# Cross attention: three one-bank slots for half tiles of maxima and four score banks, in place of two two-bank slots and three score banks

## The edit

For the cross attention alone, the maxima are computed in half tiles of 128 x 512. Each goes into one of three slots of one bank, and has its own matmul, its own wait and its own reduction, whose result goes into `part`. Behind the last tile of a head one small reduction takes the minimum of the two (negated) halves for all eight tiles into `shift`, and the transpose waits for it. The bank saved is a fourth score bank. The self attention keeps its slots and banks.

```diff
--- before.py
+++ after.py
@@ -386,7 +386,8 @@
     HEADS = GROUPS * HPG
     RING = 4
     HALVES = 2
-    E_BANKS = 3
+    E_BANKS = 3 if causal else 4
+    SLOTS = 3
     READY = 5 if norm else 3
     EARLY = ((0, 1), (2, 3), (7,)) if causal else ((0,), (1,), (2,), (3,))
     LATE = ((6,), (5,), (4,)) if causal else ((4,), (5,), (6,), (7,))
@@ -462,7 +463,9 @@
             neg_half, minus = s.sb("neg_half", [P, 1]), s.sb("minus", [P, 1])
             den_sb = s.sb("den", [H, S])
             rden = s.sb("rden", [P, NC, H])
-        mx = [s.wide(f"mx{i}") for i in range(2)]
+        mx = [s.wide(f"mx{i}") for i in range(2)] if causal else [s.bank(f"mx{i}") for i in range(SLOTS)]
+        part = None if causal else [s.sb(f"part{i}", [P, NC, NS]) for i in range(2)]
+        combined = s.sem("combined")
         et = [s.bank(f"et{i}") for i in range(E_BANKS)]
         acc = s.bank("acc")
 
@@ -516,6 +519,13 @@
                 place[tile], number[tile], freed[tile] = (b % 2, e * HALF), len(number), last_in[b % 2]
             last_in[b % 2] = len(number)
 
+        halves = [(*tile, h) for group in mx_order() for tile in group for h in range(NS)]
+        half_number = {half: i for i, half in enumerate(halves)}
+
+        def half_scores(n, j, h):
+
+            return mx[half_number[n, j, h] % SLOTS][:, :]
+
         def scores(n, j, a, z):
 
             buffer, at = place[n, j]
@@ -656,6 +666,12 @@
                 for j in group if n < HEADS else ():
                     if j == EARLY[0][0]:
                         pe.wait_ge(qk_in[n % RING], 7 * 16 * (n // RING + 1))
+                    if not causal:
+                        for h in range(NS):
+                            wait(pe, mx_read, half_number[n, j, h] - SLOTS + 1)
+                            pe.matmul(half_scores(n, j, h), qst[n % RING][0:K_MAX, j * P:(j + 1) * P],
+                                      kst[n % RING][0:K_MAX, h * HALF:(h + 1) * HALF], start=True, stop=True).then_inc(mx_done, 1)
+                        continue
                     wait(pe, mx_read, freed[n, j])
                     for a, z in query_tile_blocks(j):
                         last = pe.matmul(scores(n, j, a, z), qst[n % RING][0:K_MAX, j * P:(j + 1) * P],
@@ -703,7 +719,10 @@
 
             def turn_max(n):
 
-                pe.wait_ge(mx_read, number[n, LATE[-1][-1]] + 1)
+                if causal:
+                    pe.wait_ge(mx_read, number[n, LATE[-1][-1]] + 1)
+                else:
+                    pe.wait_ge(combined, n + 1)
                 bank_free("row", n)
                 pe.transpose(turned(n), shift[n % 2][:, :], ident[:, :]).then_inc(turn_done, 1)
 
@@ -943,6 +962,15 @@
         def _(dve):
             def reduce_tiles(n, group):
                 for j in group if n < HEADS else ():
+                    if not causal:
+                        for h in range(NS):
+                            dve.wait_ge(mx_done, half_number[n, j, h] + 1)
+                            dve.tensor_reduce(part[n % 2][:, j, h:h + 1], half_scores(n, j, h), AX.X, ALU.max, negate=True)\
+                               .then_inc(mx_read, 1)
+                        if j == LATE[-1][-1]:
+                            dve.wait_ge(mx_read, half_number[n, j, NS - 1] + 1)
+                            dve.tensor_reduce(shift[n % 2][:, 0:NC], part[n % 2][:, :, :], AX.X, ALU.min).then_inc(combined, 1)
+                        continue
                     dve.wait_ge(mx_done, number[n, j] + 1)
                     out = shift[n % 2][:, j:j + 1]
                     if causal:
@@ -951,8 +979,6 @@
                         dve.tensor_tensor_reduce(out=scores(n, j, 0, end), in0=scores(n, j, 0, end),
                                                  in1=tri_sb[:, S - end:S], scale=-1.0, scalar=3e38, op0=ALU.add,
                                                  op1=ALU.min, accum_out=out).then_inc(mx_read, 1)
-                    else:
-                        dve.tensor_reduce(out, scores(n, j, 0, S), AX.X, ALU.max, negate=True).then_inc(mx_read, 1)
 
             def max_rows(n):
```

## The program it belongs to

```python
def _mha(x, kv, Wq, Wk, Wv, mask, causal):
    m = mask[:, None]
    Q = jnp.einsum('bsd,hdk->bhsk', x, Wq) * m
    K = jnp.einsum('bsd,hdk->bhsk', kv, Wk) * m
    V = jnp.einsum('bsd,hdk->bhsk', kv, Wv) * m
    energy = jnp.einsum('bhsk,bhtk->bhst', Q, K)
    S = energy.shape[-1]
    lengths = jnp.sum(energy[:, :, 0, :] != 0, axis=-1)
    cols = jnp.arange(S)
    energy = jnp.where(cols[None, None, None, :] >= lengths[:, :, None, None], -jnp.inf, energy)
    if causal:
        energy = jnp.where(cols[None, :] > cols[:, None], -jnp.inf, energy)
    dk = Wq.shape[-1]
    score = jax.nn.softmax(energy / jnp.sqrt(jnp.asarray(dk, energy.dtype)), axis=-1)
    out = jnp.einsum('bhst,bhtk->bhsk', score, V) * m
    B, H, Sx, dkk = out.shape
    return out.transpose(0, 2, 1, 3).reshape(B, Sx, H * dkk)
...
z = _mha(x, x, Wq1, Wk1, Wv1, mask0, causal=True)            # self attention
x1 = _layernorm(x + z, ln1_g, ln1_b)
...
z = _mha(x1, context, Wq2, Wk2, Wv2, mask1, causal=False)    # cross attention
x2 = _layernorm(x1 + z, ln2_g, ln2_b)
z = jnp.maximum(x2 @ fc1_w.T + fc1_b, 0.0) * mask0
z = (z @ fc2_w.T + fc2_b) * mask0
x = _layernorm(x2 + z, ln3_g, ln3_b)
...
scores = jnp.einsum('brd,bfd->brf', x, ctx)                  # last layer, one head
return x + jnp.einsum('brf,bfd->brd', jax.nn.softmax(scores, axis=-1), ctx)
```

## Where the time went without the edit

| what | value |
|---|---|
| median of three runs | 2903.47 us |
| the profiled execution's own time | 2902.5 us |
| its span in the profile | 2900.5 us |
| busy: TensorE, its weight loads | 2708.5 us (93%), 1976.4 us (68%) |
| busy: VectorE, ScalarE, GpSimd | 1813.8 (63%), 1313.8 (45%), 1583.2 us (55%) |
| 1400 to 1500 us (cross attention), busy TensorE, VectorE, ScalarE, GpSimd | 100.00, 70.29, 65.28, 87.90 us |
| the same stretch, granted TensorE clock | 1.00 |
| reductions of a tile of maxima (L955), 512 of 128 x 1024 | 590.2 us, mean 1210 ns |
| exponentials of the cross attention (L832), 1024 of 128 x 512 | 537.7 us, mean 601 ns |

### Profiler output for the unedited kernel

How to read it: one execution, slowest core, us unless ns; L and a number is a source line. 1 busy time by engine, 2 the same in 40 slices (tenths; PEclk the granted TensorE clock), 3 DMA queues, 4 the chain that set the end, 5 groups by cost and what they waited for, 6 DMA issues and landing times. The chain is left out here.

```text
span 2900.5 us, 53550 instructions
## 1 busy us (share of the span) xinstructions
PE 2708.5 (93%) x20504; PEld 1976.4 (68%) x20504; DVE 1813.8 (63%) x3076; ACT 1313.8 (45%) x2505; POOL 1583.2 (55%) x1452
## 2 busy tenths in 40 slices
PE   7999899999998899979999999999976997899999
PEld 6888677777776688856565665656645675777877
DVE  6443578777774666356777767677637886444443
ACT  1212355666564344226666666666642333222222
POOL 0000488888885554228888888888875775000000
PEclk9999899999999999979999999999987999899999
DMA  6554354444444667423223223222313331412211
GB/s 247 210 214 162 104 153 140 129 138 129 134 129 131 232 245 259 154 56 115 75 75 87 77 75 83 81 75 79 85 54 116 108 99 55 146 56 86 95 37 37
DMA packets 209790, 345.18 MB, mean 119 GB/s; under 512 B 33233, under 2 KB 117841, under 8 KB 209538
## 3 DMA queue, kind: packets, MB, share of 16 engines
q1 hardware_dynamic: 209538, 341.78, 37.5%
HBM read 213.72 MB, written 126.88 MB: 117 GB/s over the span
## 5 line engine op out<-in xcount | busy, mean ns | idle before, releaser
L955 DVE TENSOR_REDUCE cross_shift<-cross_mx 128x1 f32<-128x1024 f32 x512 | 590.2, 1210 | 129.5 <-PE cross_mx L661 129.5
L832 ACT ACTIVATE cross_weights<-cross_et 128x512 f32<-128x512 f32 x1024 | 537.7, 601 | 205.3 <-PE cross_et L717 198.9
L897 POOL TENSOR_TENSOR cross_chain<-cross_chain,cross_weights 128x1024 f32<-128x1024 f32 x192 | 454.6, 2405 | 0.0
L951 DVE CUSTOM_DVE_ANT_0 self_mx<-self_mx,self_tri 128x128 f32<-128x128 f32 (+7 forms) x512 | 372.0, 780 | 52.1 <-PE self_mx L661 45.9
L897 POOL TENSOR_TENSOR cross_chain<-cross_weights 128x1024 f32<-128x1024 f32 x128 | 312.7, 2444 | 134.4 <-ACT cross_weights L832 134.4
L832 ACT ACTIVATE self_weights<-self_et 128x512 f32<-128x512 f32 x576 | 302.2, 605 | 183.4 <-PE self_et L717 182.9
L661 PE MATMUL cross_mx<-cross_k_stack,cross_q_stack 97*128 97x512 f32 x1024 | 366.6, 440 | 13.3 <-DMA cross_k_stack<-len_mask 11.7
L887 POOL TENSOR_TENSOR self_pair<-self_weights 128x896 f32<-128x896 f32 (+3 forms) x256 | 335.9, 1334 | 0.0
L717 PE MATMUL cross_et<-cross_q_stack,cross_k_stack 99*128 99x512 f32 x1024 | 331.8, 404 | 0.8 <-ACT cross_weights L832 0.6
L661 PEld LDWEIGHTS cross_mx<-cross_k_stack,cross_q_stack 97*128 97x128 f32 x1024 | 166.6, 192 | 122.2 <-DVE cross_shift L955 63.9
L734 PE MATMUL cross_acc<-cross_weights,cross_v 128*32 128x256 f32 x4096 | 247.5, 382 | 0.0
(11 more groups left out here) (272 smaller groups left out, 4845.6 us busy)
## 6 DMA issues: line engine op xcount, KB each, us to landing
self_k_stack<-k_split SPq DMA_DIRECT2D x192, 128.0 KB
self_q_stack<-q_split SPq DMA_DIRECT2D x192, 128.0 KB
cross_k_stack<-k_split SPq DMA_DIRECT2D x192, 128.0 KB
cross_q_stack<-q_split SPq DMA_DIRECT2D x192, 128.0 KB
proj_raw<-in_xt SPq DMA_DIRECT2D x16, 1024.0 KB, 8.2
v_heads<-all_v_batch SPq DMA_DIRECT2D x6, 2048.0 KB, 8.3
q_split<-proj_stage0hi SPq DMA_DIRECT2D x16, 512.0 KB, 2.6
q_split<-proj_stage0lo SPq DMA_DIRECT2D x16, 512.0 KB, 4.6
```

The source lines that it names most:

```text
L832: act.activation(pt[n % 2][buffer][:, at:at + width], bank_of(n, k)[:, 0:width], ACT.Exp, scale=SCALE)\
L897: pool.tensor_tensor(chain[n % 2][c][:, :], so_far[:, :], pt[n % 2][i][:, :], ALU.add).then_inc(sum_done, 1)
L951: dve.tensor_tensor_reduce(out=scores(n, j, 0, end), in0=scores(n, j, 0, end), in1=tri_sb[:, S - end:S], scale=-1.0, scalar=3e38, op0=ALU.add,
L955: dve.tensor_reduce(out, scores(n, j, 0, S), AX.X, ALU.max, negate=True).then_inc(mx_read, 1)
```

## A guess before measuring

TensorE was taken to bound the cross attention, with small waits inside; 0.3 + 0.55 = 0.85 us a head, 54 us over 64 heads, taken as 50, gave 2953 us, range 2922 to 2985.

## Measured

The kernel now needs 1.4% more time.

The changed kernel takes 2943.31 us (median of four runs, 2942.57 to 2950.33), the kernel before 2903.7 us (one run more than in the table above). The ratio is 1.0136, with a 95% interval of 1.0112 to 1.0161: 1.4% slower, about 40 us, and the interval leaves out 1. The profiled execution took 2950.33 us, with a span of 2948.5 us, 48.0 over that of before.

The account below looks back on a forecast made before the run.

Parts of the forecast that it names:

- The last half of a burst waits for the fifth reduction: Cross attention: three slots hold a tile and a half; the later burst's fifth reduction ends at 3.65 us.
- The bursts: Cross attention heads: later burst 4.6 us against 4.3, earlier 4.9 against 4.3; 0.85 us more a head.
- Slower pace of the halves: VectorE in each burst: eight half reductions follow every 0.63 us, needing about 5.0 us, not 4.6.
- The combining reduction hides: End of each head: about 0.15 us, hidden behind the values matmuls that precede the transpose of the maxima.
- The fourth score bank gives little: Score blocks: it removes 26.7 us of waits, but inside bursts whose end VectorE sets, so little is kept.
- The strongest counter-way: Cross attention: score waits delayed the maxima; VectorE starts 0.3 us sooner, 26.7 us go: 2877 us; faster given 0.10.

## Afterwards

### Why the prediction was right

A head of the cross attention has two bursts, in each of which TensorE alternates four tiles of maxima with eight score blocks before it turns to the values matmuls. Times in a burst are counted from its first matmul.

**The main cause.** The kernel got slower because three one-bank slots hold a tile and a half of maxima where there was room for two tiles. In both bursts TensorE must wait for VectorE's reductions near the end, and with less room it waits longer: before, the load of the last tile went at 3.19 us and the burst took 4.3; now the load of the last half goes at 3.67 us in the later burst and 3.91 in the earlier, and they take 4.58 and 4.81. A fourth slot in place of the fourth score bank, all else as changed, brought the kernel from 2943.31 to 2885.79 us (with the score banks at three in both, from 2947.75); taking work from the reductions alone, three slots kept, brought it to 2927.76 (maxima of 480 of the 512 columns only) and 2854.12 us (of 256). Both levers act on the same wait, that of TensorE's loads for reductions: 159.1 us in the changed kernel, 63.9 before, and 42.5 with the fourth slot, 144.5 with 480 columns and 19.1 with 256. As a sum, with three score banks throughout and 2907.26 us for the kernel before on that chip: halves in four slots save 21 us, taking the fourth slot away costs 62, and 40 of loss remain. The run with 480 columns, in which VectorE has the pace of before, puts about half of this loss (19 us) down to the halves being slower to reduce; the other 20 us are the missing room less what the smaller pieces give back.

**The last half of a burst waits for the fifth reduction.** Right. The forecast said that with three slots the eighth half of a burst must wait for the fifth reduction. In the later burst the reductions start 0.54 us after the first matmul and follow each other every (4.88 - 0.68) / 7 = 0.60 us; the fifth thus ends at 0.54 + 0.68 + 4 x 0.60 = 3.62 us, and the eighth half's load goes at 3.67 (1313.91 - 1310.24). The forecast was 3.65 and 3.7; two small errors offset there, a start 0.04 us too early and five reductions 0.07 us too long (3.15 and not 3.08).

**The bursts.** Forecast 4.9 and 4.6 us, measured 4.81 and 4.58; forecast 0.85 us a head, measured 0.77, or 49 us for 64 heads. The earlier burst was the one sized a little too high. Its reductions do start at 0.80 us, behind the row copies, but at 0.60 us each the fifth ends at 3.87 us and not at 3.95; the last half's load goes at 3.91 (1307.04 - 1303.13), and 0.90 us later the burst is over.

**Slower pace of the halves.** Right in kind, too large in size. The forecast was 0.63 us from one reduction to the next; it was 0.60. A half took 676 ns against 1210 for a whole tile, and eight of them 4.85 to 4.88 us where four whole ones took 4.59 to 4.62. The forecast had about 5.0: it divided the length of four wide reductions by four, which counts the tail of the last one as part of the pace. The Trainium skill (VectorE: DVE Perf Modes, The TRN2 errata) gives a VectorE operation from PSUM to SBUF as 120 cycles plus one per element (with no perf mode) at 0.96 GHz, which makes an estimate of 658 and 1192 ns for these reductions; both rows of this case are 18 ns above it. The Trainium skill (same page, The DRAIN you can't avoid) has the next operation wait until the pipe is empty, but says that a next one "that is not held starts earlier". Here the start-to-start distance, 0.60 us, is shorter than the 0.68 us that the profile shows for one, so each starts before the end shown for the one ahead. So two halves cost only 2 x 0.60 - 1.13 = 0.07 us more than a tile, with 1.13 = (4.59 - 1.21) / 3 for the wide ones; the forecast's figures make this 2 x 0.63 - 1.155 = 0.105.

**The combining reduction hides.** Right: it takes 0.17 us and in a steady head is done 1.69 us before the transpose of the maxima.

**The fourth score bank gives little.** Right in the outcome, wrong in the reason. The waits of score blocks for ScalarE went from 33.0 to 3.7 us, but with three score banks and the three slots they are 5.1 us too, the bursts the same within 0.01 us, and the ratio 1.0146 against 1.0136. The waits went because TensorE, held by the reductions, no longer runs ahead of ScalarE; the forecast had said that the bank removes them.

**The strongest counter-way.** It said that score waits delayed the maxima, that halves let VectorE start sooner, and that the 26.7 us of score waits would go with nothing lost elsewhere, 2877 us. The waits went, but something was lost. The sooner start came in the later burst alone, 0.54 us in place of 0.78. With four slots the halves do pay, 21 us, for the sooner start and the finer release together; with three they are worth less than the lost half tile.

**The total.** 2953 us was forecast and 2943.31 measured, 50 us of loss against 40. Of these 10 us the traces account for little. The traced execution, 2950.33 us, has the 48 us that the bursts account for; the other three runs of the changed kernel took 2942.57 to 2943.49 us with a mean granted clock of 0.970 or 0.971 instead of the 0.967 of the two traced executions, before and after. They have no trace, so where those 7 us lie stays open.

### What to carry to other kernels

Before trading buffer granularity for count, add up how much work the slots hold: three halves are less than two wholes, and where the producer already waits for its consumer it will wait longer. Compute when the k-th buffer comes free (the consumer's start, plus its duration, plus its pace times the items before) and compare it with when the producer wants it; here that gave each burst to 0.1 us. A wait that disappears from the table is no saving when a longer one on the same engine has taken its place. Smaller pieces did pay in this kernel where the total room was kept.

### What the runs showed of the hardware

- VectorE's reductions out of PSUM in a row started 1.13 us apart at 1024 columns, 0.60 at 512, 0.56 at 480 and 0.33 at 256 ((1.42 - 0.42) / 3): the wide one costs 0.07 us less than two halves, while by single durations (1.210 and 0.676) it would be 0.14. Splitting cost VectorE less than single durations suggest.
- With operands and banks free, the 512-column matmuls of this stage started every 0.233 us at a granted clock of 1.00, while the profile called TensorE 100% busy both with them (1400 to 1500 us with 256 columns reduced) and before, where a burst took 0.3 to 0.4 us more for its waits; the changed kernel, slower than both, still had 99% (99.18 of the same 100 us). The busy share did not show what there was to gain.
